# Third layer's edges by tiles across the partitions, ends of tiles mended behind; one step moved in the last layer

## Chip, core and metric

The kernel runs on one core of a Trainium2 chip. The metric is the device time of one execution in microseconds (us). Three executions of the kernel before took 5489.9, 5501.09 and 5514.18; the median counts.

## What is computed

Four layers of a graph network over N = 3125 nodes with 128 features and E = 100000 edges, sorted by their target node `dst`, with random sources `src`. After each, `x = layernorm(x + layer(x))`. The third layer (called layer 2 in the code, which counts from 0) is attention over the edges of a target node, with 8 heads of 16:

```python
q, k, v = x @ q_w, x @ k_w, x @ v_w                 # nodes x 8 heads x 16
score = (q[dst] * k[src]).sum(-1) * scale           # one per edge and head
m = segment_max(score, dst)
p = exp(score - m[dst])
out = segment_sum(p * v[src], dst) / segment_sum(p, dst)
```

Then come an output matrix, batchnorm, a feed-forward part of 512 and batchnorm again. The last layer (layer 3) takes, per target node, `segment_max(z[dst] @ Wd + z[src] @ Ws + w * ww + bm, dst)` over its edges.

## The kernel before

The kernel goes through its stages one after the other, each behind a barrier: setup, then for each layer its edges, its carry (where there is one) and its nodes. Within a stage each engine has its own instruction stream, written out by hand, and streams wait for each other by semaphores. SP (SyncE) and POOL (GpSimd) start the DMAs; an indirect one (`indirect_dma_start`) gathers or scatters 128 rows of a table in DRAM by 128 indices in SBUF. There is no planner and no priority; the order in each stream is all that sets the order of work.

**Setup** (0 to 193). POOL scatters and ScalarE clears four tables in DRAM; VectorE and TensorE compute which edges begin and end a segment (the edges of one target). Its constants include `m.lower`.

**Third layer's edges**, `layer2_edges` (L1784). The edges are cut into 128 lanes of T = 784 consecutive ones, lane p in partition p. A column is 128 edges, one of each lane. `LOOPS` = 14 turns of `RING` = 4 halves of `HALF` = 14 columns go through the 784 columns.
- POOL gathers, for each column, one row of `table2` (key and value of the source, 1 KB) per partition (L1863): 14 gathers a half, once the ring's buffer is free and its indices are staged by ScalarE (L1883).
- SP loads 14 columns of `seg_rows` (L1835), in which only the first edge of a segment has its target's query; VectorE carries it along the lane, one column at a time (`carry`, L1925).
- VectorE multiplies queries and keys (L1934), sums by head (L1936), and takes the running maximum of each segment in both directions with two scans (`maxima_step`, L1175 to L1180). ScalarE takes the exponential (L1886). VectorE weighs the values (L1950, and L1953 and L1955 for what comes over from the half before) and sums them along the lane, one column at a time (L1962), the queries' carry between its steps.
- SP stores 14 columns of states (136 sums and 8 maxima) to `rows2` (L1844). `layer2_nodes` later gathers from there the state at the last edge of each segment (L2038).

The order in VectorE's stream around this is `add_up` (L1943): the 14 steps of L1962 of one half, with the steps of L1925 for the half two ahead and the six scoring steps for the next one put between them.

**Its carry**, `carry_sums` (L1468), called for this layer with `m.rows2, 1, H2`: segments that go over the end of a lane are mended. The 128 lanes' last states are turned (L1513), scanned (L1545) and merged into the first rows of the next lanes, which POOL gathers (L1501) and writes back (L1504), one instruction each.

**Last layer's edges**, `layer3_edges` (L2278). 28 turns of `BODY` = 28 columns, in two halves of 14. Of each turn 22 columns are gathered by POOL (14 in the first half, 8 in the second; L2348), and the other 6 (`FOUND`) are found by TensorE: `NB` = 25 blocks of the table, held in SBUF in three bf16 parts, times one-hot columns that VectorE makes (L2443), two matmuls per part and block, so 150 (L2412); ScalarE evicts them (L2397) and TensorE turns them into rows (L2418). VectorE adds each half's gathered or found rows (L2457) and takes the running maximum by columns (L2472). ScalarE's order in a turn is:

```python
scale(i, 0, HALF)                                   # L2385, waits for the last turn's sums
eng.wait_ge(hot_used, i * NB + NB)
eng.wait_ge(turned, i)
eng.activation(turned_rows, found, ACT.Copy).then_inc(evicted, 1)          # L2397
stage(i, 0, i * HALF + HALF)                        # L2375: indices of the next turn's first half
scale(i, 1, HALF - FOUND)
stage(i, 1, i * (HALF - FOUND) + HALF)
```

`stage` waits until the gathers that used the index buffer have landed, and POOL starts a half's gathers when its indices are staged and VectorE has summed the half whose buffer they take.

## Time and profile before

| what | value |
|---|---|
| median of three executions | 5501.09 us |
| the profiled execution | 5501.1 us, its span 5499.3 |
| TensorE busy | 2135.2 us (39%), granted clock 0.699 in the mean |
| VectorE busy | 3691.7 us (67%) |
| ScalarE busy | 1821.7 us (33%) |
| GpSimd busy | 3823.7 us (70%) |
| DMA | 817.70 MB in 281786 packets, 149 GB/s |
| third layer's edges | 2919 to 4173 |
| last layer's edges | 4323 to 5420 |

Busy time counts what an engine executes, not the instructions that only wait. A share of the span is an average over stages, so it says little of what limits one stage; the rows further down are of single stages. PE is TensorE, DVE VectorE, ACT ScalarE, POOL GpSimd. The granted clock is a share of TensorE's full speed of 2.4 GHz.

### The profile page before, as it was taken

The page shows a single profiled execution, that of the slowest core. Times are in us where ns is not written, and L with a number is a line of the kernel's source. Part 1 is how long each engine was busy: PE and PEld are TensorE (multiplying, and loading weights), DVE is VectorE, ACT ScalarE, POOL GpSimd, SP SyncE. Part 2 cuts the span into 40 slices and gives each one's busy share as a digit, 9 for nine tenths or more (in the row PEclk, how much of TensorE's full clock was granted, in tenths as well). Part 3 has the DMA queues.
Part 4 walks back from the last instruction along what each step waited for, and adds up shares of the span by engine and source line. Part 5 has one row for each costly group of instructions (what it writes and reads, how often), then busy time and mean ns, then how long its engine had stood idle before and what let it go on. Part 6 is the DMA issues. An engine that isn't in the chain of part 4 may idle for free. (4 is left out here: it accounts for less than half of the span.)

```text
span 5499.3 us, 61157 instructions
## 1 busy us (share of the span) xinstructions
PE 2135.2 (39%) x11828; PEld 1201.7 (22%) x11828; DVE 3691.7 (67%) x8513; ACT 1821.7 (33%) x5774; POOL 3823.7 (70%) x2937
## 2 busy tenths in 40 slices
PE   2699999998600000000020000000002477677665
PEld 1354444444300000000010000000001244444433
DVE  9676666664578888877875666666666555555555
ACT  0333333332337887777821000000001321212211
POOL 0688888887178777877536888888883367666663
PEclk9899999999855555555555555555555788888887
DMA  9555555555336666666635555555552222222221
GB/s 405 152 105 98 102 92 102 98 96 107 101 106 252 220 243 240 224 230 229 233 129 167 168 170 174 177 170 169 173 170 89 64 85 92 91 85 96 90 92 62
DMA packets 281786, 817.70 MB, mean 149 GB/s; under 512 B 62405, under 2 KB 177621, under 8 KB 269522
## 3 DMA queue, kind: packets, MB, share of 16 engines
q1 hardware_dynamic: 99250, 506.75, 25.2%
q0 software_dynamic: 169776, 248.56, 20.4%
q10 hardware_dynamic: 12528, 60.37, 2.7%
q14 instruction: 219, 1.79, 0.1%
q8 instruction: 13, 0.21, 0.0%
HBM read 366.96 MB, written 448.51 MB: 148 GB/s over the span
## 5 line engine op out<-in xcount | busy, mean ns | idle before, releaser
L1863 POOL DMA_INDIRECT arena<-table,arena x784 | 990.1, 1263 | 238.8 <-issue 238.8
L623 POOL DMA_INDIRECT tab<-arena x560 | 987.6, 1764 | 190.1 <-issue 157.2
L1513 PE MATMUL psum<-ident,arena 128*128 128x128 f32 x15 | 3.7, 428 | 2529.9 <-DVEq L1541 2529.9
L2348 POOL DMA_INDIRECT arena<-table,arena x622 | 723.2, 1163 | 366.4 <-ACT arena L2375 184.5
L745 PE MATMUL psum<-arena 128*128 128x512 bf16 (+1 forms) x4704 | 960.2, 359 | 0.0
L1286 POOL DMA_INDIRECT arena<-table,arena x588 | 711.2, 1209 | 189.1 <-issue 177.4
L2412 PE MATMUL psum<-arena 128*128 128x512 bf16 x4050 | 714.9, 339 | 122.7 <-issue 73.8
L1332 ACT ACTIVATE arena<-arena 128x128 f32<-128x128 f32 x1974 | 599.0, 388 | 192.6 <-DVE arena L1440 94.7
L1513 PEld LDWEIGHTS psum<-ident,arena 128*128 128x128 f32 x15 | 2.7, 213 | 2530.4 <-DVEq L1541 2530.2
L1440 DVE SCALAR_TENSOR_TENSOR arena<-arena 128x512 f32<-128x512 f32 x728 | 544.5, 748 | 13.4 <-issue 0.8
L745 PEld LDWEIGHTS psum<-arena 128*128 128x128 bf16 x4704 | 436.7, 100 | 481.6 <-issue 38.6
L2412 PEld LDWEIGHTS psum<-arena 128*128 128x128 bf16 x4050 | 410.9, 102 | 416.6 <-issue 164.5
L2457 DVE TENSOR_TENSOR arena<-arena,psum 128x1792 f32<-128x1792 f32 (+1 forms) x56 | 91.6, 1635 | 419.9 <-DMA arena<-table,arena 292.4
L1934 DVE TENSOR_TENSOR arena<-arena 128x1792 f32<-128x1792 f32 x56 | 113.4, 2025 | 352.7 <-DMA arena<-table,arena 247.8
L780 ACT ACTIVATE arena<-psum 128x387 f32<-128x387 f32 x224 | 98.8, 441 | 696.3 <-POOLq L622 489.7
L2443 DVE TENSOR_SCALAR arena<-arena 128x768 bf16<-128x768 f16 x675 | 287.9, 427 | 35.5 <-issue 23.1
L681 DVE SCALAR_TENSOR_TENSOR arena<-arena 128x128 f32<-128x128 f32 x784 | 278.1, 355 | 25.4 <-issue 3.0
L2472 DVE SCALAR_TENSOR_TENSOR arena<-arena 128x128 f32<-128x128 f32 x784 | 269.3, 343 | 35.8 <-issue 15.5
L2397 ACT ACTIVATE arena<-psum 128x768 f32<-128x768 f32 x27 | 21.9, 810 | 801.1 <-DMA arena<-table 654.2
L1962 DVE SCALAR_TENSOR_TENSOR arena<-arena 128x136 f32<-128x136 f32 x784 | 274.1, 350 | 16.7 <-DVE arena L1955 15.9
L1925 DVE SCALAR_TENSOR_TENSOR arena<-arena 128x128 f32<-128x128 f32 x784 | 269.7, 344 | 16.3 <-issue 8.9
L1286 POOL DMA_INDIRECT xT<-table,arena x196 | 230.3, 1175 | 59.7 <-issue 58.8
(406 smaller groups left out, 4381.7 us busy)
## 6 DMA issues: line engine op xcount, KB each, us to landing
rows<-arena SPq DMA_DIRECT2D x56, 3808.0 KB
arena<-seg_rows SPq DMA_DIRECT2D x112, 896.0 KB
rows<-arena SPq DMA_DIRECT2D x56, 1008.0 KB
seg_rows<-arena ACTq DMA_DIRECT2D x28, 1792.0 KB
rows<-arena SPq DMA_DIRECT2D x56, 896.0 KB
arena<-table,arena POOLq DMA_INDIRECT x1994
arena<-src_lanes SPq DMA_DIRECT2D x56, 448.0 KB
tab<-arena POOLq DMA_INDIRECT x560
```

The costliest lines, as they stand in the source:

```text
L623: eng.indirect_dma_start(out=m.tabs[j], out_offset=bass.IndirectOffsetOnAxis(ap=idx[g][:, k:k + 1], axis=0), in_=rows[g][:, k, 0:D], in_of ...
L681: eng.scalar_tensor_tensor(out=xr[h][:, j, :], in0=prev, scalar=keeps[:, s:s + 1], in1=xr[h][:, j, :], op0=ALU.mult, op1=ALU.add).then_inc ...
L745: t = eng.matmul(ps[:, c, 0:w], part[n // 2 % PAIRS][:, n % 2, :], hot[n % HOTS][:, lo:lo + w], start=False, stop=False, skip_group_check= ...
L1286: eng.indirect_dma_start(out=feat[k][:, j, :], out_offset=None, in_=m.table1, in_offset=bass.IndirectOffsetOnAxis(ap=idx[k][:, j:j + 1], a ...
L1332: eng.activation(apart[:, t, r * D:(r + 1) * D], feat[k][:, t, 0:D], ACT.Copy, scale=hot[k % 2][:, t, r:r + 1]).then_inc(masked, 1)
L1440: v.put(eng.scalar_tensor_tensor(out=row[:, j, 0:SUM], in0=row[:, j - 1, 0:SUM] if j else old, scalar=keeps[h][:, j:j + 1], in1=apart[:, j ...
L1863: eng.indirect_dma_start(out=kv[k][:, j, :], out_offset=None, in_=m.table2, in_offset=bass.IndirectOffsetOnAxis(ap=idx[k][:, j:j + 1], axi ...
L1925: eng.scalar_tensor_tensor(out=q[k][:, j, :], in0=q[k][:, j - 1, :] if j else q[k - 1][:, HALF - 1, :], scalar=carry_keeps[k % 2][:, j:j + ...
L1962: v.put(eng.scalar_tensor_tensor(out=row[:, j, 0:MAX], in0=row[:, j - 1, 0:MAX] if j else old, scalar=keeps[h][:, j:j + 1], in1=row[:, j, ...
L2348: eng.indirect_dma_start(out=feat[h][:, j, :], out_offset=None, in_=m.table3, in_offset=bass.IndirectOffsetOnAxis(ap=idx[h][:, j:j + 1], a ...
L2412: t = eng.matmul(found[:, c:c + w], part[:, b, :], hot[b][:, c:c + w], start=(b == 0 and p == 0), stop=(b == NB - 1 and p == 2))
L2443: eng.tensor_scalar(hot[b], keys, block_ids[:, b:b + 1], None, ALU.is_equal).then_inc(hot_made, 1)
```

## The change

**Third layer.** The edges now lie in 784 tiles of 128 consecutive edges, the edge's place in its tile being the partition. A unit is `UNIT` = 7 tiles; 28 turns of 4 units go through them.
- SP loads per unit the queries of 7 tiles (as before, only a segment's first edge has one), the targets of their edges as f16 rows broadcast to all partitions, and 56 rows of marks for the scans; VectorE compares the targets with its own edge's target (`match`), which gives for each tile a 128 x 128 matrix of ones where two edges have the same target.
- TensorE multiplies this matrix with the queries (`ask`, 7 matmuls), so that every edge gets its segment's query. VectorE multiplies with the keys and sums by head (`score`). TensorE turns the scores (56 rows of 128 edges), VectorE scans them for the maximum in both directions (`maxima`), TensorE turns them back, VectorE takes the difference (`measure`) and ScalarE two exponentials of it, one into PSUM. VectorE weighs the values (`weigh`) and TensorE multiplies with the same matrix again (`add`, 7 matmuls of 136 columns), which sums each segment's part of the tile. ScalarE evicts the sums and the maxima, and SP stores them.
- The steps of L1925 and L1962 are gone.

**Its carry** is `carry_tiles`: the same mending, over the ends of 784 tiles instead of 128 lanes, in 7 groups of 112, so with 7 gathers and 7 scatters of rows.

**Setup** loads `dst` and `src` a second time by tiles, turns them, makes the marks and the rows to be mended, and stores them to five tables in DRAM. `m.lower` is gone.

**Last layer.** `stage(i, 0, ...)` stands ahead of the waits for the matmuls and of the eviction.

```diff
+TB = 112
+TG = T // TB
...
-                eng.affine_select(out=m.lower[:, :], in_=m.ones[:, :], compare_op=ALU.is_gt, fill=0.0, base=0,
...
+                eng.activation(tile_c[0:TB], tile_dst[0:TB], ACT.Identity, bias=centre[0:TB]).then_inc(tile_parts, 1)
+                eng.activation(tile_s[0:TB], tile_src[0:TB], ACT.Copy).then_inc(tile_parts, 1)
+                eng.activation(tile_c16[0:TB], tile_dst[0:TB], ACT.Identity, bias=centre[0:TB]).then_inc(tile_parts, 1)
...
+                        eng.activation(turned[:, at:at + n], ps[:, 3 + b, 0:n], ACT.Copy).then_inc(tiles_kept, 1)
...
+                for h in range(H2):
+                    eng.dma_start(m.tile_resets[:, :].rearrange("(j p h) c -> p j h c", p=TB, h=H2)[:, :, h, :], tile_keeps[0:TB]).then_inc(tiles_stored, 16)
...
+                step(eng.tensor_tensor(tile_same[0:TB], t, t[:, :, 0:1].broadcast_to([TB, TG, P]), ALU.is_equal))
+                step(eng.tensor_reduce(count_t, tile_same[0:TB], AX.X, ALU.add))
...
 def layer2_edges(nc, m, I):
...
+                def turn(i, first, last):                                  # SP
+                    for u in range(PER_TURN2):
+                        if not last:
+                            hold(eng, spread_q, nth(i, u) + 1)
+                            load_q(i + 1, u)
+                            hold(eng, matched, nth(i, u) + 1)
+                            load_keys(i + 1, u)
+                        if u or not first:
+                            store(*unit(i, u - 1))
+                        if not last:
+                            hold(eng, scanned, nth(i, u) + 2)
+                            load_resets(i + 1, u)
...
+                for j in range(TG):                                        # POOL
+                    eng.indirect_dma_start(out=first_q[0:TB, j, :], out_offset=None, in_=m.query2,
+                                           in_offset=bass.IndirectOffsetOnAxis(ap=m.tile_first[0:TB, j:j + 1], axis=0)).then_inc(first_in, 16)
+                with eng.Fori(0, TURNS) as i:
+                    for u in range(PER_TURN2):
+                        hold(eng, staged[u], i + 1)
+                        hold(eng, weighed, nth(i, u) + 1)
+                        for j in range(UNIT):
+                            eng.indirect_dma_start(out=kv[u][:, j, :], out_offset=None, in_=m.table2,
+                                                   in_offset=bass.IndirectOffsetOnAxis(ap=idx[u][:, j:j + 1], axis=0)).then_inc(landed[u], 16)
...
+                def exponentials(i, u):                                    # ACT
+                    hold(eng, gapped, nth(i, u) + 2)
+                    eng.activation(p_in, gap[u % 2], ACT.Exp, scale=-1.0).then_inc(exped, 1)
+                    eng.activation(pv[u % 2][:, :, SUM:MAX], per_tile(gap[u % 2]), ACT.Exp, scale=-1.0).then_inc(exped, 1)
+                def keep(i, u, new):
+                    eng.activation(rows[u % 2][:, :, MAX:R2], per_tile(top_T[:, 0:S]), ACT.Copy).then_inc(top_kept, 1)
+                    hold(eng, added, nth(i, u) + 3)
+                    for b, (a, n) in enumerate(BANK):                      # 3, 3 and 1 tiles
+                        ins = eng.activation(rows[u % 2][:, a:a + n, 0:MAX], ps[:, 2 + b, 0:n * WIDE].rearrange("p (k f) -> p k f", f=WIDE), ACT.Copy)
...
+                    for a in range(UNIT):                                  # PE, ask
+                        t = eng.matmul(asked[:, a, :], hot[u][:, a, :], q[u][:, a, :], start=True, stop=True)
...
+                            t = eng.matmul(ps[:, 2 + b, a * WIDE:(a + 1) * WIDE], hot[u][:, at + a, :], pv[u % 2][:, at + a, :], start=True, stop=True)
...
+                def turn(i, first, last):                                  # PE
+                    for u in range(PER_TURN2):
+                        if u + 1 < PER_TURN2 or not last:
+                            ask(*unit(i, u + 1))
+                        turn_scores(i, u)
+                        if u or not first:
+                            add(*unit(i, u - 1))
+                        turn_maxima(i, u)
...
+                def match(i, u):                                           # DVE
+                    eng.tensor_tensor(hot[u], keys[u], spread(dst_of[:, of(i, u)], 2, [P, UNIT, P]), ALU.is_equal).then_inc(matched, 1)
+                def score(i, u):
+                    eng.tensor_tensor(prod, asked, kv[u][:, :, 0:D], ALU.mult).then_inc(multiplied, 1)
+                    eng.tensor_reduce(per_tile(e[u % 2][:, 0:S]), by_head(prod), AX.X, ALU.add).then_inc(reduced, 1)
+                def measure(i, u):
+                    eng.tensor_tensor(gap[u % 2], top_T[:, 0:S], e[u % 2][:, 0:S], ALU.subtract).then_inc(gapped, 1)
+                def weigh(i, u):
+                    eng.tensor_tensor(by_head(pv[u % 2][:, :, 0:D]), by_head(kv[u][:, :, D:2 * D]), spread(per_tile(p_in), 3, [P, UNIT, H2, D2]),
+                                      ALU.mult).then_inc(weighed, 1)
+                def maxima(i, u):
+                    eng.tensor_tensor_scan(fwd[0:S, :], resets[u][0:S, 0:P], e_T[0:S, :], -BIG, ALU.add, ALU.max).then_inc(forward, 1)
+                    eng.tensor_tensor_scan(top[u % 2][0:S, ::-1], resets[u][0:S, 1:P + 1][:, ::-1], fwd[0:S, ::-1], -BIG, ALU.add, ALU.max).then_inc(scanned, 1)
+                def turn(i, first, last):
+                    for u in range(PER_TURN2):
+                        score(i, u)
+                        if u or not first:
+                            measure(*unit(i, u - 1))
+                        if u + 2 < PER_TURN2 or not last:
+                            match(*unit(i, u + 2))
+                        if u or not first:
+                            weigh(*unit(i, u - 1))
+                        maxima(i, u)
...
+def carry_tiles(nc, m, states):
...
+                for k, of in ((MAX, wide[1]), (VALUE, None), (SUM, wide[0])):  # PE
+                    for j in range(TG):
+                        t = eng.transpose(ps[:, 2 * k + j // 4, j % 4 * TB:(j % 4 + 1) * TB], ...)
...
+                    v.put(eng.tensor_tensor_scan(run[MAX][:, 1 + at:1 + at + n], neg[:, at:at + n], turned_to(MAX, g), run[MAX][:, at:at + 1], ALU.add, ALU.max))
...
+                v.then(eng.tensor_tensor(ex[:, 0, :], run[MAX][:, 0:T], neg, ALU.add))
+                v.then(eng.tensor_tensor(ex[:, 0, :], ex[:, 0, :], run[MAX][:, 1:T + 1], ALU.subtract))
...
+                    v.then(eng.tensor_tensor_scan(run[k][:, 1:T + 1], ex[:, 0, :], add[k], 0.0, ALU.mult, ALU.add))
...
 def layer3_edges(nc, m, I):
...
                     scale(i, 0, HALF)
+                    stage(i, 0, i * HALF + HALF)
                     eng.wait_ge(hot_used, i * NB + NB)
                     eng.wait_ge(turned, i)
                     eng.activation(turned_rows, found, ACT.Copy).then_inc(evicted, 1)
-                    stage(i, 0, i * HALF + HALF)
                     scale(i, 1, HALF - FOUND)
...
-        carry_sums(nc, m, m.rows2, 1, H2)
+        carry_tiles(nc, m, m.rows2)
```

## Rows read from the trace of the kernel before

**Rows 1.** Stretches by stage: us, busy us of each engine (count), granted clock, DMA share, GB/s

```profile
2917.00:4172.00 1255.00, 0.00 (x0) 0.00 (x0) 826.86 (x2078) 101.63 (x414) 991.09 (x785) 0.50 0.51 169
4172.00:4184.00 12.00, 1.80 (x6) 1.00 (x6) 4.38 (x22) 0.63 (x2) 1.94 (x2) 0.50 0.04 12
...
4323.00:5420.00 1097.00, 749.17 (x4212) 439.71 (x4212) 595.85 (x1719) 223.75 (x739) 723.15 (x622) 0.83 0.28 90
```

**Rows 2.** Groups by line, 3000 to 4100: busy us, mean ns, idle before and releasers

```profile
L1863 POOL DMA_INDIRECT arena<-table,arena x700 | 888.8, 1270 | 213.3 <-issue 213.3
L1962 DVE SCALAR_TENSOR_TENSOR arena<-arena 128x136 f32<-128x136 f32 x700 | 244.6, 349 | 14.3 <-DVE arena L1955 14.3
...
L1934 DVE TENSOR_TENSOR arena<-arena 128x1792 f32<-128x1792 f32 x50 | 101.3, 2025 | 309.9 <-DMA arena<-table,arena 226.9 <-issue 83.0
```

**Rows 3.** Third layer, instructions in time: start us, duration us, engine, line, [idle before, releaser]

```profile
3510.28 2.03 DVE L1934 TENSOR_TENSOR arena<-arena 128x1792 f32<-128x1792 f32 x1 [6.63 <-issue]
...
3511.25 1.88 POOL L1863 DMA_INDIRECT arena<-table,arena  x1 [0.30 <-issue]
...
3512.76 2.02 DVE L1936 TENSOR_REDUCE arena<-arena 128x112 f32<-128x1792 f32 x1
3513.43 0.95 POOL L1863 DMA_INDIRECT arena<-table,arena  x1 [0.30 <-issue]
...
3518.89 2.89 POOL L1863 DMA_INDIRECT arena<-table,arena  x1 [0.31 <-issue]
```

**Rows 4.** Last layer, instructions in time, 4808 to 4824

```profile
4812.04 0.59 PE L2412 MATMUL psum<-arena 128*128 128x512 bf16 x1 [2.42 <-issue]
...
4813.46 2.02 DVE L2457 TENSOR_TENSOR arena<-arena,psum 128x1792 f32<-128x1792 f32 x1 [3.07 <-DMA arena<-table]
4813.77 0.94 POOL L2348 DMA_INDIRECT arena<-table,arena  x1 [0.30 <-issue]
```

**Rows 5.** A scan in the third layer's carry, in time

```profile
4174.44 0.42 DVE L1545 TENSOR_TENSOR_SCAN arena<-whole_neg,psum 128x128 f32<-128x128 f32 x1 [1.08 <-PE psum L1513]
```

**Rows 6.** Two stretches of the third layer's nodes, columns as in rows 1

```profile
4299.50:4304.00 4.50, 4.09 (x18) 3.86 (x19) 4.23 (x18) 1.07 (x3) 0.00 (x0) 0.50 0.00 0
4305.00:4320.00 15.00, 9.35 (x65) 7.39 (x64) 10.60 (x47) 6.90 (x16) 0.00 (x0) 1.00 0.30 88
```

**Rows 7.** TensorE in those two stretches, groups of matmuls in time

```profile
4301.71 2.08 PE L2113 MATMUL psum<-w,xT 128*128 128x128 f32 x8
...
4305.26 1.16 PE L2113 MATMUL psum<-w,xT 128*128 128x128 f32 x8 [0.25 <-ACT xT L2157]
```

**Rows 8.** Setup: a scan and a pass of ScalarE, in time

```profile
147.42 0.21 DVE L451 TENSOR_TENSOR_SCAN arena<-arena 128x25 f32<-128x25 f32 x1
...
156.27 0.93 ACT L348 ACTIVATE arena<-src,arena 128x784 f32<-128x784 int32 x1
```

**Rows 9.** DMA by queue, 1396 to 1405: packets, MB, share of 16 engines

```profile
q1 hardware_dynamic: 5258, 2.61, 117.6%
```

**Rows 10.** DMA by queue, 3000 to 4100

```profile
q0 software_dynamic: 33600, 91.80, 26.6%
```

**Rows 11.** One turn of the last layer's edges, instructions in time, 5138 to 5184

```profile
5141.78 0.94 POOL L2348 DMA_INDIRECT arena<-table,arena  x1 [4.82 <-ACT arena L2375]
...
5142.39 25.36 PE L2412 MATMUL psum<-arena 128*128 128x512 bf16 x150
...
5148.02 6.46 POOL L2348 DMA_INDIRECT arena<-table,arena  x1 [0.30 <-issue]
...
5166.18 2.02 DVE L2457 TENSOR_TENSOR arena<-arena,psum 128x1792 f32<-128x1792 f32 x1 [11.56 <-DMA arena<-table,arena]
...
5173.57 0.94 POOL L2348 DMA_INDIRECT arena<-table,arena  x1 [0.30 <-issue]
...
5177.75 0.81 ACT L2397 ACTIVATE arena<-psum 128x768 f32<-128x768 f32 x1 [28.46 <-DMA arena<-table]
...
5179.41 0.94 POOL L2348 DMA_INDIRECT arena<-table,arena  x1 [4.90 <-ACT arena L2375]
```

522 lines of the change are left out of this document (367 added, 155 removed).

## Prediction

> **What bounds the kernel now.** I read the page first (its table is ahead), then the stretches of the run [rows 1], then the third layer's edge stage by groups, then single instructions in time. The profiled execution took 5501.1 us, which is the median of the three runs (5501.09) to 0.01 us, with a span of 5499.3; every sum below is made against 5501.1. The edge stage of the third layer fills 2919 to 4173, and its window of 1255 us [rows 1] shows GpSimd busy 991, VectorE 827, ScalarE 102, TensorE 0. The last layer's edge stage takes 1097 us with GpSimd busy 723, TensorE 749.
>
> In the third layer GpSimd does nothing but issue gathers. Its 700 gathers in 1100 us [rows 2] are a pitch of 1.57 us; an undisturbed one takes 0.95 and the next comes 0.30 later, so 1.25 is the floor, and 0.32 per gather is stretching. VectorE waits for the landings (it sits idle before L1934, 310 us in 50 halves), so gathers bound the stage, and VectorE matters only through what it does to them. Three gathers show that [rows 3]: the one at 3511.25 began while VectorE's L1934 (two inputs from SBUF) ran until 12.31 and ended at 13.13, 0.82 after it. The gather at 3518.89 fell into the unbroken chain of L1962 and L1925, and took 2.89. The gather at 3513.43 ran under L1936, a reduction with one input, and took 0.95. There is also a product with one input in PSUM [rows 4]: L2457 ran 2.02 us and the gather inside it took 0.94. So an instruction of VectorE with two SBUF inputs that is already running holds up the gather that starts under it, and one with one SBUF input doesn't.
>
> **Third layer, the new loop.** There are 112 units of 7 tiles; each has 7 gathers, as many rows in all as before (784 gathers). Floor per unit: 7 x 1.25 = 8.75 us. The chains of 784 L1962 and 784 L1925 go away. What VectorE does per unit, from 1792-element instructions at 2.03 us [rows 2], so 1.0 to 1.1 for 896 elements: product with queries in PSUM, reduction, comparison of keys with targets, weighing, 4.2 together; the difference of 56 columns 0.2; two scans of 128 at 0.42 each [rows 5]. That is 5.3 us of 8.75, so VectorE stays ahead.
> - Only the comparison (1.03) and the backward scan (0.42) have two SBUF inputs. A gather starts each 1.25 us. If its place under them is random it waits (1.03 x 1.03 + 0.42 x 0.42) / (2 x 1.25) = 0.5 us per unit. Bounds: 0 (they fall between starts) and 1.4 (each costs its whole length). I take 0.5, 9.25 us per unit.
> - TensorE: 14 matmuls and 2 transposes in float32 per unit. Eight such matmuls took 2.08 us in a stretch with granted clock 0.50 (1.2 GHz) and 1.16 in one at 1.00 (2.4 GHz) [rows 6, 7]. Sixteen take 4.2 or 2.3 us; the matmuls of 136 columns add little. Either level hides in 9.25, and TensorE isn't on the path. From the landing of a unit to its predecessor's buffer being free is product, reduction, difference, comparison, weighing: 4.5 us. GpSimd has 14 gathers, 17.5 us, between the end of one unit's gathers and its need of that buffer; landing takes about 3 us. The slack is 10 us.
> - ScalarE: 784 elements took 0.93 us [rows 8], so three evictions of 408, 408 and 136 take 1.3, and four small passes (indices, two exponentials, maxima) at most 0.3 each: 2.5 us. A load of its function table per turn of four units is hidden too. SyncE has four issues per unit, each below 1 us; its stores are waited for two units later.
> - DMA: queries now come and states now go in pieces of 512 and 576 bytes, 896 of each per unit, instead of 7 KB pieces. 5258 pieces of about 500 bytes went through in 9 us when nothing else ran [rows 9], 1.5 us for 896. The gathers take 26.6% of the engines [rows 10], 2.9 us per unit of 7. With 1.7 for the stores, 1.5 for the queries and about 1 for the keys (229 KB) it is 7.1 of 9.25 us. It should hold, with later landings paid from the 10 us of slack.
> - Ends: seven gathers of first queries come ahead, 8.8 us. The tail after the last gather (landing, one unit's chain through TensorE and ScalarE, store) comes to 16 us by the same durations; before, 1255 less 784 x 1.57 left 24 for both ends.
> Sum: 2 + 8.8 + 112 x 9.25 + 16 = 1063 against 1254: **-191 us**.
>
> A rule is weighed here. The Trainium skill, SBUF — State Buffer, section Who interferes with whom, says that a tensor_tensor never enters a two-port mode, and infers that it takes only the read side of the shared ports, so that descriptor generation by GpSimd is not held up by it. The trace differs [rows 3]: the gather (which also reads its indices from SBUF) ends 0.82 after L1934. By the rule taken strictly the stretching would have another cause and stay.
>
> **carry_tiles for carry_sums.** Before, 12 us [rows 1]. Now: load of tile ends 3.5, spreading on ScalarE 1.1, seven transposes 1.9, and then VectorE in series. A scan of 128 takes 0.42 and one of 25 took 0.21 [rows 5, 8], 2 ns an element, so 784 cost 1.8; three make 5.4. Five passes of 784 (1.0 each, the two products counted once each) 5, transposes back 1.9, merge of 896 and 952 elements 4. GpSimd then issues seven stores, 8.8, and they land 3 later. With barrier, about 35: **+24 us** (15 to 35).
>
> **Setup.** ScalarE's five passes of 0.5 to 1.0 us (784 elements took 0.93 [rows 8]) come ahead of the copies of weights and x, after which it clears the four tables, and this clearing ends about as late as GpSimd's scatters. VectorE gets 17 small steps, some 9 us, behind its last one; they end before the scatters but can stretch them. 3.2 MB of resets are stored beside the clearing. **+8 us** (2 to 16).
>
> **Last layer: ScalarE stages the indices of the next turn before, not after, it evicts the found rows.** One turn takes 37.6 us (5141.78 to 5179.41 [rows 11]): GpSimd issues 14 + 8 gathers, 27.5 us, loses 5.5 in the one of 6.46 us under VectorE's chain, and after the last (5173.57 + 0.94) stands idle 4.90 us until ScalarE's copy behind the eviction at 5177.75. In the new order the copy waits only for the first half's landing (before 5166.18, when L2457 uses it) and for the scaling, both long done, and the sum of that half (L2457) has freed the buffer. Then GpSimd goes on with 0.30. What is late next: the second half's gathers need the copy behind the eviction, but they come 17.5 us later. TensorE needs 25.4 for its 150 matmuls and 2.3 for eviction and transposes, 27.7 a turn, below 33.0. Gain 4.6 x 25: **-115 us**. Bounds: +86 (first rival) and -240 (the stretching of 5.5 goes as well, and TensorE's 28 bounds).
>
> **Sum:** 5501.1 - 191 + 24 + 8 - 115 = 5227, say **5230 us**. Its own range is 5130 to 5310.
>
> **The rivals.**
> - *The last layer's eviction hangs on a pause of GpSimd.* For: TensorE's matmuls of the turn end at 5167.75 (5142.39 + 25.36), yet the eviction comes at 5177.75, 3.2 us after the last gather ended [rows 11]. Against: no instruction of the program makes it wait for that. If so, moving the next 14 gathers ahead of the pause moves the eviction behind them: the turn is 27.5 + 5.5 + 3.2 until the eviction, then about 4.7 until the second half's index copy and sum let GpSimd go on, 40.9 us. +3.3 x 26 = +86. Total 5501 - 191 + 32 + 86 = 5428.
> - *The reordering changes nothing* since another wait takes the place of the copy: 5501 - 191 + 32 = 5342.
> - *Other side: TensorE and VectorE starve under unbroken gathers.* One place shows it: a matmul that waits for nothing starts 2.42 us after the one before [rows 4]. In that stretch gathers ran at the floor pitch with no long one. In the third layer this would bite at the 14 spreading and summing matmuls: GpSimd runs four units ahead (35 us), stops, and after 3 us of landing the other engines work off what is pending, 11 us, so 49 us per four units, 12.3 per unit: 1378 + 27 = 1405, +151. The point from which it decides is (1254 - 27) / 112 = 10.95 us per unit. Total 5501 + 151 + 32 - 115 = 5569. Against: here TensorE has 16 matmuls in 9 us, there 6 in 1.
> - *Two-input instructions aren't what stretches gathers*, and 0.32 per gather stays: 112 x 11.0 + 27 = 1259, no gain in the stage. Total 5501 + 5 + 32 - 115 = 5423. The three gathers above speak against it [rows 3]. The rule of the Trainium skill (SBUF — State Buffer) would come out in this way.
>
> **How the numbers follow.** Forecast 0.50, eviction behind the pause 0.27, reordering without effect 0.12, other cause of stretching 0.05, starving 0.06. The range goes from 5130 (no stretching in the third layer, part of that in the last gone) to 5450, over the first rival. A measurement of this kernel tells about 0.5%, 27 us, from no change. Faster by more 0.89 (all of the forecast and of the second rival, most of the first and of the other cause), within it 0.04, slower 0.07.
>
> **What would show it.** In the changed profile: gathers of the third layer at a pitch of 1.25 to 1.35 with few over 1.3 us; VectorE's product waiting for landings in each unit; a unit of 9.0 to 9.5 us; carry about 35. In the last layer: idle before the first gather of a turn 0.3 and a turn of 33 (or, by the rival, an eviction 3 us after the 14 gathers and a turn of 41). Wrong would be: GpSimd waiting for a buffer (units over 10.9), TensorE's matmuls with idle time of microseconds between them, or stretched gathers with nothing of two inputs above them.

## The result, and the profile after

The changed kernel took 5653.63 us (median of 10), the kernel before beside it 5504.95: ratio 1.0262, 95% interval 1.0232 to 1.0291. It is slower by 2.6% where I had forecast 5% faster, and it lies outside my range. The profiled execution has a span of 5654.1 us, 154.8 more than before. The stages, from first instruction to the next stage's first, in the two profiles:

| stage | before | after | difference | I had |
|---|---|---|---|---|
| setup | 194.1 | 216.0 | +21.9 | +8 |
| first two layers (code unchanged) | 2724.9 | 2735.1 | +10.2 | 0 |
| third layer's edges | 1253.8 | 1334.4 | +80.6 | -191 |
| its carry | 12.1 | 36.3 | +24.2 | +24 |
| its nodes | 137.9 | 136.9 | -1.0 | 0 |
| last layer's edges | 1108.8 | 1127.3 | +18.5 | -115 |
| last layer's nodes, end | 67.7 | 68.1 | +0.4 | 0 |

Stretches by stage, columns as in [rows 1], setup first:

```profile
0.00:216.00 216.00, 45.63 (x858) 37.46 (x858) 161.42 (x181) 14.79 (x24) 35.52 (x49) 0.91 0.89 330
2951.00:4285.00 1334.00, 617.05 (x3360) 557.60 (x3360) 582.78 (x788) 180.56 (x785) 778.34 (x791) 0.70 0.62 182
4285.00:4322.00 37.00, 8.32 (x42) 7.20 (x42) 14.90 (x24) 3.81 (x5) 13.36 (x15) 0.59 0.18 47
...
4458.00:5586.00 1128.00, 824.53 (x4212) 442.39 (x4212) 604.58 (x1739) 224.99 (x739) 598.02 (x623) 0.83 0.28 88
```

The third layer's edges by groups, as in [rows 2], 3100 to 4200:

```profile
L2016 POOL DMA_INDIRECT arena<-table,arena x665 | 655.3, 985 | 446.4 <-DVE arena L2150 256.4 <-issue 190.0
L2086 PE MATMUL psum<-arena 128*128 128x136 f32 x1329 | 250.2, 359 | 264.4 <-DVE arena L2150 220.7 <-issue 43.5
L2070 PE MATMUL psum<-arena 128*128 128x128 f32 x1330 | 235.6, 348 | 41.4 <-issue 21.6 <-DVE arena L2136 19.4
...
L2042 ACT ACTIVATE arena<-psum 128x408 f32<-128x408 f32 (+1 forms) x285 | 103.4, 435 | 922.7 <-remote 739.6 <-PE psum L2086 115.8 <-issue 67.3
...
L2150 DVE TENSOR_TENSOR arena<-arena,psum 128x896 f32<-128x896 f32 x95 | 103.1, 1085 | 7.4 <-ACT arena L2033 2.8 <-ACT psum L2032 0.7 <-issue 0.7
...
L2158 DVE TENSOR_TENSOR_SCAN arena<-arena,psum 56x128 f32<-56x128 f32 x94 | 38.6, 410 | 373.1 <-remote 352.8 <-PE psum L2077 20.3
...
L2144 DVE TENSOR_TENSOR arena<-psum,arena 128x56 f32<-128x56 f32 x95 | 20.3, 214 | 213.7 <-remote 183.8 <-issue 24.2 <-PE psum L2093 5.7
```

Half of the forecast's reading holds. A gather takes 985 ns where it took 1270 [rows 2]: with VectorE's chains of 784 + 784 instructions gone, most of the stretching is gone. VectorE is busy 583 us in place of 827, TensorE 617 in place of 0, at a granted clock of 0.70 in the mean. But GpSimd now waits for VectorE's L2150 (`weigh`, which frees a buffer), 256 us of these 1100, and VectorE was idle 373 us before its scan L2158 and 214 us before its difference L2144, the two that take something from TensorE late. That is 6.2 us a unit, and with VectorE's own 583 / 112 = 5.2 us it makes 11.4. (L2136, which takes the third thing from TensorE, was idle 3.0 us in all.) Seven gathers need 8.75 us, and a unit takes (1334 - 27) / 112 = 11.7.

The same stage in time, 3506 to 3533:

```profile
3506.07 1.09 DVE L2129 TENSOR_TENSOR arena<-arena 128x896 f32<-128x896 f16 x1
...
3506.37 1.61 POOL L2016 DMA_INDIRECT arena<-table,arena  x1 [0.30 <-issue]
...
3508.56 1.86 PE L2086 MATMUL psum<-arena 128*128 128x136 f32 x14 [0.59 <-DVE arena L2150]
...
3510.70 0.33 PE L2093 MATMUL psum<-ident,arena 128*128 128x128 f32 x1 [0.28 <-issue]
...
3513.41 0.27 PE L2077 MATMUL psum<-ident,arena 128*128 128x128 f32 x1
...
3515.57 0.22 DVE L2144 TENSOR_TENSOR arena<-psum,arena 128x56 f32<-128x56 f32 x1 [2.82 <-remote]
3515.60 1.09 ACT L2042 ACTIVATE arena<-psum 128x408 f32<-128x408 f32 x3 [8.29 <-remote]
...
3517.09 1.09 DVE L2150 TENSOR_TENSOR arena<-arena,psum 128x896 f32<-128x896 f32 x1
3518.31 0.95 POOL L2016 DMA_INDIRECT arena<-table,arena  x1 [0.30 <-DVE arena L2150]
...
3518.42 3.51 PE L2086 MATMUL psum<-arena 128*128 128x136 f32 x14 [4.74 <-DVE arena L2150]
...
3528.33 0.95 POOL L2016 DMA_INDIRECT arena<-table,arena  x1 [0.30 <-issue]
...
3532.46 0.41 DVE L2158 TENSOR_TENSOR_SCAN arena<-arena,psum 56x128 f32<-56x128 f32 x1 [14.29 <-remote]
3532.67 1.09 ACT L2042 ACTIVATE arena<-psum 128x408 f32<-128x408 f32 x3 [15.51 <-remote]
```

The reader is to see who is late. TensorE's sums of one unit (L2086) end at 3510.42, and ScalarE's eviction of them (L2042), which waits for nothing else once the maxima are copied, begins at 3515.60. The turned maxima (L2093) end at 3511.03; VectorE's L2144, ready since 3512.75, begins at 3515.57, in the same instant. The turned scores (L2077) end at 3513.68; the scan L2158 that waits for them begins at 3532.46, 18.8 us later, and the next eviction at 3532.67, though its matmuls (from 3518.42, 3.51 long) ended at 3521.93. Before both lies a pause of GpSimd: its last gather ended at 3529.28, 3.2 us before. That the pause releases them is tested below. Between other engines nothing is late in the same stretch: VectorE's L2150 ends at 3518.18, GpSimd's gather behind it starts at 3518.31 and TensorE's matmul at 3518.42. What is left of the stretching is in the first two rows: the gather at 3506.37 began under L2129, which has two inputs in SBUF, and ended 0.82 us after it.

The trace also has the time of each semaphore's increments. Against the end of the instruction that makes them, VectorE's and ScalarE's come 0.01 us late in the median everywhere. TensorE's come as promptly (0.01) in the first layer, under GpSimd's scatters; in this stage those of L2070, L2077 and L2086 come 5.7, 5.9 and 6.2 us late in the mean, up to 22, and those of L2093 3.6. (Not every increment is in the trace: of 112 units it has 82 to 112 for a line of TensorE and 60 to 100 for one of VectorE, and the means are over these. All of VectorE's that it has come at 0.01.) Below, "delay" is the mean for L2086 unless another is named. The scatters' pitch was 2.0 us, here it is 1.25.

The last layer, 5241 to 5305:

```profile
5244.52 1.02 POOL L2685 DMA_INDIRECT arena<-table,arena  x1 [2.69 <-DVE arena L2794]
...
5258.66 0.27 PE L2749 MATMUL psum<-arena 128*128 128x256 bf16 x1 [1.01 <-issue]
...
5260.87 0.94 POOL L2685 DMA_INDIRECT arena<-table,arena  x1 [0.30 <-issue]
5264.63 0.81 ACT L2735 ACTIVATE arena<-psum 128x768 f32<-128x768 f32 x1 [28.89 <-DMA arena<-table]
5265.33 2.40 ACT L2722 ACTIVATE psum<-edge_w,arena 128x128 f32<-128x128 f32 x8
...
5267.92 1.22 DVE L2794 TENSOR_TENSOR arena<-arena,psum 128x1024 f32<-128x1024 f32 x1 [15.67 <-ACT psum L2722]
...
5269.95 0.94 POOL L2685 DMA_INDIRECT arena<-table,arena  x1 [8.14 <-DVE arena L2794]
...
5281.32 11.86 PE L2749 MATMUL psum<-arena 128*128 128x512 bf16 x72 [1.15 <-issue]
...
5298.85 0.95 POOL L2685 DMA_INDIRECT arena<-table,arena  x1 [0.30 <-issue]
...
5299.56 0.58 PE L2749 MATMUL psum<-arena 128*128 128x512 bf16 x1 [1.13 <-issue]
...
5302.35 1.65 PE L2749 MATMUL psum<-arena 128*128 128x256 bf16 x5 [0.60 <-issue]
...
5304.03 0.81 ACT L2735 ACTIVATE arena<-psum 128x768 f32<-128x768 f32 x1 [30.20 <-PE psum L2749]
```

GpSimd ends its 8 + 14 gathers at 5261.82, none longer than 1.1 us; the eviction L2735 comes at 5264.63, 2.8 behind that, though TensorE's matmuls of the turn ended at 5258.9. The scaling (L2722), the sum (L2794) and GpSimd's next gathers hang on it: GpSimd stands still 8.14 us. A turn takes 38.0 to 40.0 us (the last one 30.6), 39.0 in the mean, against 37.6 before [rows 11].

That turn shows the late eviction most plainly, but only 4 of the 27 evictions come microseconds behind the last matmul; before the other 23 TensorE itself isn't done. In the turn that follows, 72 matmuls take 11.9 us, and the last 14, which wait for nothing that the profile shows, take 10.8: they stand up to 1.13 us apart, until from 2.5 us behind the last gather (it ended at 5299.80) the last five go through in 1.65, and the eviction follows at 5304.03. In the window 4600 to 5500 the matmuls have 154 us of such idle time. So not only TensorE's increments are late under the gathers: at the end of a long run of them its matmuls come slowly too. But for the first and the last one, the eviction lies 2.8 to 4.9 us behind the last gather.

### The profile page after: what moved, and what is told of

It reads as the page before. It is cut to its first block and busy times, and to the rows that moved or that the text cites. A ratio compares the mean times of both kernels' runs of the same rounds, so it can differ in the third digit from the quotient of the medians.

```text
span 5654.1 us, 68651 instructions
## 1 busy us (share of the span) xinstructions
PE 2828.1 (50%) x15238; PEld 1765.1 (31%) x15238; DVE 3464.0 (61%) x7245; ACT 1908.7 (34%) x6155; POOL 3504.0 (62%) x2956
## 5 line engine op out<-in xcount | busy, mean ns | idle before, releaser
L2016 POOL DMA_INDIRECT arena<-table,arena x784 | 771.0, 983 | 522.9 <-DVE arena L2150 298.7
L2749 PE MATMUL psum<-arena 128*128 128x512 bf16 x4050 | 789.7, 349 | 241.6 <-issue 195.4
L2685 POOL DMA_INDIRECT arena<-table,arena x622 | 597.9, 961 | 497.9 <-DVE arena L2794 321.5
L1378 POOL DMA_INDIRECT arena<-table,arena x588 | 715.7, 1217 | 189.1 <-issue 176.8
L837 PEld LDWEIGHTS psum<-arena 128*128 128x128 bf16 x4704 | 435.0, 99 | 476.9 <-issue 30.6
L1532 DVE SCALAR_TENSOR_TENSOR arena<-arena 128x512 f32<-128x512 f32 x728 | 545.3, 749 | 10.8
L2042 ACT ACTIVATE arena<-psum 128x408 f32<-128x408 f32 x336 | 121.9, 435 | 1065.1 <-remote 835.7
L2086 PE MATMUL psum<-arena 128*128 128x136 f32 x1568 | 295.3, 359 | 308.8 <-DVE arena L2150 261.7
L2794 DVE TENSOR_TENSOR arena<-arena,psum 128x1792 f32<-128x1792 f32 (+1 forms) x56 | 91.6, 1636 | 478.8 <-ACT psum L2722 443.2
L2086 PEld LDWEIGHTS psum<-arena 128*128 128x128 f32 x1568 | 270.3, 258 | 335.5 <-issue 319.9
L2070 PE MATMUL psum<-arena 128*128 128x128 f32 x1568 | 280.8, 351 | 84.9 <-DMA arena<-seg_rows 33.5
L2158 DVE TENSOR_TENSOR_SCAN arena<-arena,psum 56x128 f32<-56x128 f32 x112 | 45.9, 410 | 447.6 <-remote 424.7
L2070 PEld LDWEIGHTS psum<-arena 128*128 128x128 f32 x1568 | 263.8, 261 | 103.3 <-issue 103.3
L2735 ACT ACTIVATE arena<-psum 128x768 f32<-128x768 f32 x27 | 21.9, 811 | 812.1 <-PE psum L2749 696.5
```

The lines of the kernel that those rows point to most:

```text
L837: t = eng.matmul(ps[:, c, 0:w], part[n // 2 % PAIRS][:, n % 2, :], hot[n % HOTS][:, lo:lo + w], start=False, stop=False, skip_group_check= ...
L1378: eng.indirect_dma_start(out=feat[k][:, j, :], out_offset=None, in_=m.table1, in_offset=bass.IndirectOffsetOnAxis(ap=idx[k][:, j:j + 1], a ...
L1532: v.put(eng.scalar_tensor_tensor(out=row[:, j, 0:SUM], in0=row[:, j - 1, 0:SUM] if j else old, scalar=keeps[h][:, j:j + 1], in1=apart[:, j ...
L2016: eng.indirect_dma_start(out=kv[u][:, j, :], out_offset=None, in_=m.table2, in_offset=bass.IndirectOffsetOnAxis(ap=idx[u][:, j:j + 1], axi ...
L2042: ins = eng.activation(rows[u % 2][:, a:a + n, 0:MAX], ps[:, 2 + b, 0:n * WIDE].rearrange("p (k f) -> p k f", f=WIDE), ACT.Copy)
L2070: t = eng.matmul(asked[:, a, :], hot[u][:, a, :], q[u][:, a, :], start=True, stop=True)
```

## The experiments

Theory H (held signals): while GpSimd issues gathers unbroken, TensorE's semaphore increments are held back and get through only at times, or some 3 us behind the last gather. What waits for TensorE is late by that, in both stages. Rivals: the order in the last layer is a gain hidden by something else (R); the chain of waits in a unit is simply 11.7 us long (C); DMA traffic is the cause, not GpSimd's gathers (D). Unless said otherwise, an edit is to the changed kernel, and a stage time is that of the windows view from its first instruction to the next stage's. e1, e2, e15, e16 and e17 were timed in rounds; the others were run once, with a profile.

**e1: the last layer's old order.**

```diff
-                    stage(i, 0, i * HALF + HALF)
                     eng.wait_ge(hot_used, i * NB + NB)
                     eng.wait_ge(turned, i)
                     eng.activation(turned_rows, found, ACT.Copy).then_inc(evicted, 1)
+                    stage(i, 0, i * HALF + HALF)
```

> The changed kernel with ScalarE's old order in the last layer (indices staged behind the eviction); third layer as changed. Theory H (held signals): TensorE's semaphore increments are held back while GpSimd's gathers go on unbroken, in both stages; the old order gives the last layer its pause of 5 us per turn back, so its edge stage returns to 1097 to 1105 us from 1123, total 5635, and the third layer's stage stays at 1334. Rival R (the reordering is a gain that other things hide, as I had forecast): the last layer's stage is longer with the old order, by up to 115 us.

5619.04 us against 5477.71 for the kernel before, ratio 1.0254 (1.0237 to 1.0271). In its profile the last layer's stage takes 1083.7, 43.6 less than in the changed kernel's, the third layer's 1329.6. R falls.

**e2: the new order alone, on the kernel before.** The edit of e1 the other way round.

> The kernel before with only ScalarE's new order in the last layer. Theory H: the last layer's edge stage goes from 1104 to about 1123 us (turns of 39 us, gathers no longer stretched, TensorE's increments late), total 5505 + 19 = 5524. Rival R: 5505 - 115 = 5390.

5520.4 against the same 5477.71: ratio 1.0074 (1.0057 to 1.0091). The stage takes 1126.9, against 1108.8. TensorE's matmuls and GpSimd's gathers there, with the evictions:

```profile
L2412 PE MATMUL psum<-arena 128*128 128x512 bf16 (+1 forms) x3598 | 700.3, 349 | 163.7 <-issue 161.4
L2348 POOL DMA_INDIRECT arena<-table,arena x532 | 508.9, 956 | 432.9 <-DVE arena L2457 284.9 <-issue 148.0
...
L2398 ACT ACTIVATE arena<-psum 128x768 f32<-128x768 f32 x24 | 19.4, 810 | 716.0 <-PE psum L2412 600.2 <-DMA arena<-table 115.7
```

In the turns no gather takes over 1.5 us (956 ns in the mean; 1185 before), and GpSimd is idle for VectorE's L2457, not for ScalarE. TensorE's matmuls have 161 us of idle time for which the profile shows no wait; in the same 940 us before it was 59. So the reordering does what it says, and it costs time by itself. How much: e2 is 43 us over the kernel before beside it (5520.4 against 5477.7), and e1's stage is 44 us under the changed kernel's. The pair of stages here gives only 18, because the kernel before has two turns of 49 us in its one profile, where the others take 37.6; e1's has none. 43 is the better figure.

**e3: the third layer's gathers left out.** SyncE loads 896 consecutive rows per unit, as many bytes as the 7 gathers bring; the wrong edges' keys and values are used.

```diff
-                        for j in range(UNIT):
-                            eng.indirect_dma_start(out=kv[u][:, j, :], out_offset=None, in_=m.table2, ...)
...
+                def load_kv(i, u):
+                    eng.dma_start(kv[u], m.table2[0:UNIT * P, :].rearrange("(k p) f -> p k f", p=P)).then_inc(landed[u], 16)
```

> The changed kernel with the 784 gathers of keys and values in the third layer's edge stage left out; SyncE loads 896 consecutive rows of the table per unit instead (same bytes, wrong rows), so GpSimd does nothing in the loop. Theory H: TensorE's increments come within 0.1 us of the end of its matmuls, and a unit takes 7 to 9 us (bound by the chain of VectorE, TensorE, ScalarE or by the DMA engines), so the stage is 800 to 1000 us. Rival C (the chain of waits per unit is simply long): unit stays near 11.6 us and the stage near 1330. Rival D (it is the DMA traffic, not GpSimd, that holds the increments or the loads): increments stay late by microseconds and the stage stays over 1200.

The stage takes 759.5 us, 6.5 a unit, and the delay is 0.01 us.

```profile
L2042 ACT ACTIVATE arena<-psum 128x408 f32<-128x408 f32 (+1 forms) x276 | 100.2, 436 | 224.9 <-PE psum L2086 224.9
...
L2158 DVE TENSOR_TENSOR_SCAN arena<-arena,psum 56x128 f32<-56x128 f32 x93 | 37.8, 406 | 0.0
```

VectorE's scan is idle 0.0 us before it in 600 us where it was 373 in 1100, and the DMA engines are busier than with gathers. C falls: the unit's chain, with all its handshakes, is 6.5 us. D falls too: 319 GB/s hold nothing. All 575 us between 759 and 1334 come with the gathers, although these by themselves need only 980. TensorE ran at a granted clock of 0.97 here and 0.70 there, and was busy 442 us in place of 617: up to 175 of the 575 could go by way of the clock, the rest not.

**e4 and e5: GpSimd waits for its landings**, behind each unit (e4) or behind every second one (e5).

```diff
                         for j in range(UNIT):
                             eng.indirect_dma_start(out=kv[u][:, j, :], ...).then_inc(landed[u], 16)
+                        if u % 2:                                            # e5 only
+                            hold(eng, landed[u], 16 * UNIT * (i + 1))
```

> The changed kernel in which GpSimd waits, behind each unit's 7 gathers of the third layer, until they have landed, so it stands still about 3 us per unit. Theory H: TensorE's increments get through in each pause, delays over 5 us vanish, and a unit takes 8.8 + 3.3 = 12.1 us, gathers never waiting for a buffer: stage 1380 us, 46 more than 1334. Rival C: the pause is added to a stage that waits for buffers anyway; if the chain of a unit takes 11.6 us whatever GpSimd does, the stage stays at 1334 with GpSimd still waiting for VectorE's L2150.

> As e4, but GpSimd waits for its landings only behind every second unit (14 gathers). In e4 a unit took 12.5 us, the increments coming with a mean delay of 0.7 us. Theory H: the pause of 3.3 us is paid once per two units, 17.5 + 3.4 = 20.9 us, if the three handshakes of a unit fit between the bursts: stage 1200 us, 134 below the changed kernel. If a run of 14 is already long enough to hold increments (delays of 5 us and more), two units take 24 us or more and the stage is 1330 or above.

e4: stage 1412, 12.4 a unit, delay 0.62. e5: stage 1218, 10.6 a unit, delay 3.65; the total is 5543 where the changed kernel has 5654. Groups of GpSimd and of the scan that waits for TensorE, e4 and then e5:

```profile
L2016 POOL DMA_INDIRECT arena<-table,arena x626 | 608.5, 972 | 495.0 <-DMA arena<-table,arena 248.7 <-issue 246.3
...
L2159 DVE TENSOR_TENSOR_SCAN arena<-arena,psum 56x128 f32<-56x128 f32 x89 | 36.7, 412 | 40.7 <-issue 33.0 <-PE psum L2078 7.7
```

```profile
L2016 POOL DMA_INDIRECT arena<-table,arena x661 | 655.9, 992 | 344.7 <-issue 290.9 <-DMA arena<-table,arena 27.2 <-DVE arena L2152 26.6
...
L2160 DVE TENSOR_TENSOR_SCAN arena<-arena,psum 56x128 f32<-56x128 f32 x93 | 38.1, 410 | 225.6 <-remote 207.1 <-PE psum L2079 11.8 <-issue 6.5
```

The wait for a buffer (L2150) is gone in e4 and 27 us in e5. In e4 the delays are nearly gone, but 3.6 us are paid per unit in the mean. Holding gathers back took 116 us off the stage in e5: that neither C nor D explains.

**e6, e7, e11, e14: shorter breaks**, in which GpSimd clears a buffer that nobody uses: 128 x 128 behind each gather (e6), 128 x 1024 behind each unit (e7), 128 x 2048 behind each (e11) or each second unit (e14). **e12** has e5's pause behind every second unit and e7's break behind the others.

```diff
+                        hold(eng, paced, nth(i, u) + 1)
+                        eng.memset(apart, 0.0).then_inc(paced, 1)            # e7
```

> The changed kernel in which GpSimd clears 128 x 128 elements of an unused buffer behind each gather of the third layer's loop (0.2 us and some 0.3 to issue), so the pitch of gathers goes from 1.25 to about 1.75 us and a unit to 12.3 us, stage 1400. What it tells apart: if it is the unbroken issuing of gathers that holds TensorE's increments, short breaks free them and GpSimd never waits for VectorE; if it is that gathers are still on their way in the DMA queue (each takes 3 us to land, so at a pitch of 1.75 one is always on its way), the increments stay late by microseconds and the stage is longer than 1400.

> The changed kernel in which GpSimd clears 128 x 1024 elements of an unused buffer behind each unit's 7 gathers, a break of about 1.3 us, shorter than the 3 us that a gather takes to land. If a break must outlast the landing, it frees nothing: the delays stay at 3 to 20 us, and the stage at 1334 or a little more. If any break of the issuing frees the increments, units come at 8.8 + 1.3 = 10.1 us and the stage at 1130 to 1200.

> As e7, with the break behind each unit twice as long (128 x 2048 elements, about 1.9 us): unit 8.8 + 2.2 = 11.0 us if GpSimd then never waits for VectorE, stage 1230 to 1250, 10 to 30 above e7's 1221; if the longer break frees more increments than it costs, the stage is below 1221.

> The third layer with both: a pause until the landing behind every second unit (e5) and a break of 1.3 us behind the others (e7). Two units take 17.5 + 3.4 + 1.3 = 22.2 us if nothing else waits, stage 1270. e5 alone gave 1213 with increments 3.6 us late in the mean. If e5's remaining waits come from increments held in its runs of 14, the break pays for itself and the stage stays at 1210 to 1220; else it is 1250 to 1280.

> The changed kernel in which GpSimd clears 128 x 2048 elements of an unused buffer behind every second unit (a break of 2.2 us per 14 gathers; e5 stood still 3.3 us there, until the landing). If a break of 2.2 us lets the held increments through as in e11, two units take 17.5 + 2.2 = 19.7 us and the stage is 1130 to 1180; if it must last to the landing, the stage is above e5's 1213.

Gathers in a run, the time without gathers between the runs (from the end of the last one to the next start; 0.3 us with nothing in between), the delay, and the stage:

| kernel | run, break | delay | stage |
|---|---|---|---|
| changed | until the ring of four units is full | 6.2 | 1334 |
| e6 | 1, 0.4 us | 6.0 | 1290 |
| e7 | 7, 1.1 us or more | 4.9 | 1225 |
| e14 | 14, 2.0 us or more | 5.7 | 1304 |
| e12 | 7, by turns 1.1 us and to the landing | 1.6 | 1261 |
| e5 | 14, to the landing | 3.7 | 1218 |
| e11 | 7, 2.0 us | 0.4 | 1262 |
| e4 | 7, to the landing | 0.6 | 1412 |

One break of e11, then GpSimd in e11 and in e14:

```profile
3506.61 1.82 POOL L2021 MEMSET arena<- 128x2048 f32 x1
```

```profile
L2018 POOL DMA_INDIRECT arena<-table,arena x637 | 653.7, 1026 | 181.3 <-issue 166.3 <-POOL arena L2021 15.0
...
L2162 DVE TENSOR_TENSOR_SCAN arena<-arena,psum 56x128 f32<-56x128 f32 x91 | 37.4, 411 | 45.7 <-PE psum L2081 20.5 <-issue 13.7 <-remote 11.3
```

```profile
L2018 POOL DMA_INDIRECT arena<-table,arena x613 | 605.7, 988 | 315.4 <-issue 178.0 <-DVE arena L2155 137.5
...
L2163 DVE TENSOR_TENSOR_SCAN arena<-arena,psum 56x128 f32<-56x128 f32 x88 | 36.0, 410 | 289.5 <-remote 249.1 <-issue 34.4 <-PE psum L2082 5.9
```

Breaks of 2.0 us behind 7 gathers free the increments (0.4), behind 14 they don't (5.7), and there GpSimd waits for L2155 again: behind its 14 gathers it stood 4.1 us in the mean, the wait for the buffer included. GpSimd was at work for 1.82 of e11's 1.98 us, so it is the gathers that must stop, not GpSimd. e14's expectation was wrong: a break's length alone doesn't decide. Put per 14 gathers, the breaks that were put in are 2.0 us (e14), 2.3 (e7), 3.0 (e5), 4.0 (e12 and e11) and 7.2 (e4), and the delays 5.7, 4.9, 3.7, 1.6 and 0.4, and 0.6. Whether the length of the run or the gathers' mean rate decides, these runs don't tell. e6 was priced wrong too (0.4 between gathers where 0.8 was expected, and 0.3 is there without it): its breaks are only 0.1 us more, so it says little of breaks; why its stage is 44 us shorter is open. The cheapest stage was not the one with the shortest delays: each break is paid for, and 1218 to 1225 is the least found.

**e8: narrow gathers**, 32 of 256 columns; keys and values are left out but for these 128 bytes, which come from other rows.

```diff
-                            eng.indirect_dma_start(out=kv[u][:, j, :], out_offset=None, in_=m.table2,
+                            eng.indirect_dma_start(out=kv[u][:, j, 0:32], out_offset=None, in_=m.table2.rearrange("n (k f) -> (n k) f", f=32),
```

> The changed kernel with gathers of the third layer's loop that bring 32 of the 256 columns (128 bytes for 1 KB; the rest of keys and values stays zero and the rows are others, so the numbers are not those of the layer). As many gathers, rows and descriptors as before, an eighth of the bytes. If the bytes hold TensorE's increments, they come in time and the stage falls to about 1000 us (9 us per unit). If it is the gathers' number of rows, whatever their bytes, the delays stay at 3 to 6 us in the mean and the stage within 50 us of 1334.

Stage 1334.0, delay 6.3, with 114 GB/s in place of 182. The bytes don't matter, down to an eighth of them; as many gathers of as many rows hold the increments as before.

**e9, e10: the last layer in the new order, with pauses** to the landing behind each half (e9), or breaks of e7's kind behind its 7th, 14th and last gather (e10), on the kernel before.

```diff
                     gather(i, 0, HALF)
+                    hold(eng, landed[0], 16 * (i * HALF + HALF))
                     hold(eng, summed, 2 * i + 1)
                     gather(i, 1, HALF - FOUND)
+                    hold(eng, landed[1], 16 * (i * (HALF - FOUND) + HALF))
```

> The kernel before with ScalarE's new order in the last layer and with GpSimd waiting for its landings behind each half's gathers there. Theory H: in e2 (the order alone) gathers no longer wait for ScalarE, but TensorE's increments are late and a turn takes 39 us; with two pauses of 3.3 us a turn is 17.5 + 3.3 + 10 + 3.3 = 34 us if the increments then come in time, the stage about 1000 us and the total 100 below the kernel before. If a run of 14 gathers is by itself long enough to upset TensorE and VectorE, turns stay at 38 to 39 and the total at 5500 to 5520.

> The kernel before with ScalarE's new order in the last layer and with a break of 1.3 us (GpSimd clears 128 x 1024 elements of an unused buffer) behind the 7th and 14th gather of the first half and the 8th of the second. Theory H by e7: short breaks free the increments only in part; a turn of 27.5 + 3.8 = 31.3 us at best, 34 to 37 as the increments' delays allow, total 20 to 150 below the kernel before.

One run each, with the kernel before at 5477.9 beside them: e9 5502.8, stage 1105.7; e10 5525.7, stage 1130.9. Neither gives the gain: e9 is in the 5500 to 5520 expected if a run of 14 gathers is long enough to hold the increments, e10 is 48 over the kernel before where 20 to 150 under it was expected. In e9 turns of 27 to 32 us, what TensorE's work allows, stand beside turns of 39 to 54, 38.9 in the mean. What sets the long ones was not taken apart.

**e13: the marks stored once** per tile, and not once per tile and head.

```diff
-                for h in range(H2):
-                    eng.dma_start(m.tile_resets[:, :].rearrange("(j p h) c -> p j h c", p=TB, h=H2)[:, :, h, :], tile_keeps[0:TB]).then_inc(tiles_stored, 16)
+                eng.dma_start(m.tile_resets[:, :].rearrange("(j p) c -> p j c", p=TB), tile_keeps[0:TB]).then_inc(tiles_stored, 16)
```

> The changed kernel with the marks' rows stored once per tile instead of once per tile and head (0.4 MB in one store instead of 3.2 MB in eight; the load of a unit repeats them over the heads). If these stores are what lengthened the setup, its end moves from 216 back to 200 to 205 and the total falls by 11 to 16 us; if ScalarE's and VectorE's passes did it, it stays at 216. The third layer's stage stays at 1334.

The end of setup, in the changed kernel and in e13:

```profile
169.90 32.23 SPq L362 DMA_DIRECT2D tile_resets<-arena  x8
...
202.17 3.23 SPq L364 DMA_DIRECT2D tile_neg<-arena  x1
...
216.06 0.98 POOL L699 DMA_INDIRECT arena<-in_x_dram,lane_first  x1 [19.18 <-POOLq L104]
```

```profile
169.37 0.34 SPq L361 DMA_DIRECT2D tile_resets<-arena  x1
...
170.39 0.32 SPq L363 DMA_DIRECT2D tile_neg<-arena  x1
...
202.20 0.98 POOL L698 DMA_INDIRECT arena<-in_x_dram,lane_first  x1 [5.96 <-POOLq L104]
```

In the changed kernel SyncE needs 32 us to issue the eight stores, the last (L364) goes out at 202 and the next stage starts at 216; in e13 all are out at 170.7 and it starts at 202. 14 of the 22 us are these stores; 8 are left for the passes, as I had for all. The total didn't fall (5655.5, one run): in this job's profile the last layer took 1157 where it had 1127. In that job, which also ran e14, e15 and e16, the kernel before took 5522 in the median, so its times stand only beside each other.

**e15 to e18: put together.** e15 is e14's breaks, e13's store and e1's order; e16 the same with e5's pauses; e17 is e16 without e13's store; e18 is e16 again, once, beside e17.

> The changed kernel with e14's breaks, e13's single store and e1's old order in the last layer. From the parts: changed kernel 5654, less 18 to 44 for the order, less 11 to 16 for the store, less what e14 gives (110 to 200): 5400 to 5510, against 5478 to 5505 for the kernel before.

> The same with e5's pauses until the landing instead of e14's breaks: 5543 (e5) less 18 to 44 less 11 to 16, 5483 to 5514, within 0.5% of the kernel before.

> The changed kernel with e5's pauses in the third layer and e1's old order in the last, marks stored as in the changed kernel. From e5 (5543) less 18 to 44 for the order: 5499 to 5525, third layer's stage 1213, within 1% of the kernel before. If the stage is near 1260 here too, e16's loss was the chip's and not the marks'.

> e16's kernel once more beside e17. If the marks' repeated load is what costs, its third-layer stage is again about 1260 with e17's at 1213; if the chip made it, both stages are equal within 15 us, and this kernel is 12 to 14 us faster than e17 by its setup.

e15: 5621.46, ratio 1.0193 (1.0148 to 1.0238), over its expected 5400 to 5510, since e14's break gave 30 us and not the 110 to 200 that it was counted with. e16: 5578.89, ratio 1.0119 (1.0069 to 1.0169), over its expected 5483 to 5514, third layer's stage 1268. e17: 5505.14, ratio 1.0037 (1.001 to 1.0064), stage 1224. e18: 5484.96 in one run beside 5490.19 for the kernel before, stage 1222. So the marks' repeated load costs the loop nothing in e18, and e16's stage of 1268 was that job's; why e16's profile had delays of 5.3 us where e18 has 4.7 is open. With the pauses, the old order and the single store, the changed kernel is where the kernel before is: e18 is one run, 5 us under a kernel whose own runs beside it go from 5470 to 5508. No version was found that beats it.

## Why the prediction was wrong, point by point

**Bound and stretching.** Right: gathers were stretched by VectorE's two-input chains, and without these they take 0.95 to 1.0 us. The inference of the Trainium skill that I weighed (SBUF — State Buffer, Who interferes with whom), that a tensor_tensor doesn't hold up descriptor generation, would have kept the stretching. The trace doesn't bear it out: 985 ns for 1270, and gathers that begin under the tensor_tensor L2129 still end 0.82 us after it, as under L1934 before. The rival of another cause falls.

**The step that failed** was "Either level hides in 9.25, and TensorE isn't on the path", and behind it the slack of 10 us. I costed TensorE by its busy time, 2.3 to 4.2 us per unit, and a handshake with it at nothing. Busy time was low (617 us in 112 units is 5.5), which by itself would have changed nothing. But a unit has three handshakes from TensorE to VectorE in series, and while gathers run they come 5.7, 5.9 and 3.6 us after their matmuls in the mean. The first hides behind other work; at the other two VectorE stood idle, 6.2 us a unit where I had nothing. e3 shows the same waits between the compute engines at 6.5 us a unit with no gathers, and e5 that holding the gathers back for a while speeds the stage up. The term "112 x 9.25" was 112 x 11.7: 271 us of the miss of 424.

**The third rival was right**, with 0.06 of the chance: GpSimd fills the ring of four units, stops, and 3 us later the rest works off what is pending. I had 12.3 us a unit, past its deciding point of 10.95; it was 11.7, and +151 became +81, because some increments get through during a run. One part of it was wrong: VectorE doesn't starve by itself, it waits for TensorE. My argument against, "here TensorE has 16 matmuls in 9 us, there 6 in 1", looked at TensorE's load, and the lighter load didn't help: its increments came 6 us late all the same. [rows 4] had the mark, a matmul waiting 2.42 us in an unbroken run.

**The last layer.** "The copy waits only for the first half's landing": true, and GpSimd did go on with 0.30. The step that failed here was "the second half's gathers need the copy behind the eviction, but they come 17.5 us later": I put nothing for that wait, and GpSimd stood 8.1 us in it in the turn shown, since the eviction came behind the added gathers. With it failed "27.7 a turn" for TensorE, which took its matmuls at their own pace. The first rival's mechanism, 0.27 of the chance, is what happened: the eviction comes 2.8 to 4.9 us behind the last gather, wherever that is, so the gathers put ahead of it push it back. What the rival didn't have is that mostly the matmuls themselves are late. Its 40.9 us were 39.0, since the stretched gather (5.5 us) went, a wait of 2.7 for L2794 came, and the eviction came up to 4.9 behind the gathers and not 3.2. The sum was +18.5 us in the stage between the two profiles, -115 in my forecast: 134 us of the miss; without the two long turns before, the cost is 43 (e2, e1).

The stretched gather had even helped: in the turn of [rows 11] increments come at once during its 6.46 us and behind it, and when no gather is stretched (two turns of 26 before) the turn takes 49. e17's profile has four such turns and e18's none, with the same code there, and the stages are 1127.5 and 1080.6. Each is 11.5 us, so they may make part of the spread between runs of one kernel that has the old order.

**I took the two for alternatives.** By the runs both have one cause, and by my own prices together they gave 5501 + 151 + 32 + 86 = 5770. The range stopped at 5450, over the first rival alone.

**Carry**: 35 us forecast, 36.3 measured. **Setup**: 8 forecast, 21.9 measured; the step that failed was "3.2 MB of resets are stored beside the clearing": they are, but the last store is issued behind them, at 202, and lands past everything else (e13: 14 us of it). **The first two layers** are 10 us longer in the changed kernel's profile. Unchanged code there took 1241 to 1245 us for the second layer's edges in the profiles with the old setup and 1245 to 1269 in those with the new one; the cause stays open.

What is shown and what isn't: that TensorE's increments come late with GpSimd's gathers and not without, that bytes don't matter, and that breaks between the gathers free them, is shown in the third layer (e3, e8, e4, e11). In the last layer it is read from the trace (the same lateness, eviction tied to the last gather), and e1 and e2 show only that the order costs the time. Which path increments and gathers share is not shown. The Trainium skill (Perfetto Trace Analysis, Tensor Engine Instruction) says that a matmul's reported end is an estimate, and that the increment is sent when PSUM has acknowledged the write. By that, the delay could lie in the acknowledgement or in the increment, and no run here tells the two apart.

## What to carry to other kernels

Where GpSimd issues gathers back to back, cost each handshake out of TensorE at several microseconds, not at its matmul (3.6 to 6.2 in the mean here): count those that stand in series per gather buffer, and keep them at one or none, or plan for breaks between the gathers. Before work is moved from VectorE to TensorE beside gathers, look in the trace for consumers of TensorE that begin together, about 3 us behind GpSimd's last gather: that mark was in this trace already. And when two rivals rest on one mechanism, price them together.

## What the runs showed of the hardware that I had not expected

- TensorE's increments were held under gathers at a pitch of 1.25 us (mean 6.2 us, up to 22), those of VectorE and ScalarE not (0.01 in the median); under the first layer's scatters at 2.0 us TensorE's came in 0.01.
- TensorE's matmuls slowed as well: in the last layer's turn up to 5304 the last 14 took 10.8 us without a wait that the profile shows, after 72 in 11.9.
- An eighth of the bytes per gather changed nothing (1334 us both times); the same bytes by SyncE's direct loads held nothing (0.01).
- 2.0 us without gathers freed the increments behind 7 gathers (0.4 left), though GpSimd was busy clearing a buffer for 1.82 of them, and not behind 14 (5.7 left); waiting for the landing there, 3.0 us, left 3.7.
- Holding back GpSimd, which I had taken to bound the stage, made it faster: 1334 to 1218 by pauses of 3.0 us behind each 14 gathers.
